# Deformable sampling: row coordinates spread over the partitions by DMA through DRAM instead of by TensorE, four PSUM banks, 24 of 72 points dense, finer order on VectorE

## The diff under test

It does five things in `layer3`. (1) The matmuls that spread the row coordinates, and their bank, are gone. SyncE instead stores the 128 x 24 coordinates of a tile to DRAM, transposed, one value of 4 bytes at a time (`lay`), and reads them back for three points at a time with a broadcast to all 128 partitions (`spreading`, 8 DMAs of 192 KB per tile), into two SBUF buffers; ScalarE reads those. (2) The bank that is free becomes a fourth bank for the sets. (3) 24 points are sampled densely instead of 21, so 48 are gathered instead of 51. (4) VectorE's order has a slot per product: one product, then one other piece of work; the weightings and sums, the steps of `points` and those of `windows` are split into parts (`offsets`, `places`, `shares`; `rows`, `crossed`) and dealt out over the 24 slots. (5) The entries of the gathers are computed ahead of the shares, and the order of TensorE, ScalarE and SyncE follows. The arithmetic per point is the same. The rest of the diff is the same steps under new names and in the new order.

```diff
-    SETS, BANKS = WINDOW_POINTS, 3
+    SETS, BANKS = WINDOW_POINTS, 4
...
-            ps_back, ps_corner, ps_wide = ms.psum("l3c_ps_back"), ms.psum("l3c_ps_corner"), ms.psum("l3c_ps_wide")
+            ps_back, ps_corner = ms.psum("l3c_ps_back"), ms.psum("l3c_ps_corner")
+            spread = [moe.cut(P, 3 * P), ms.sbuf("l3c_spread", [P, 3 * P])[:]]
+            heights = nc.dram_tensor("l3c_heights", (2, SETS, P), F32).ap()
+            laid, spread_in = ([ms.sem(f"l3c_{name}{k}") for k in range(2)] for name in ("laid", "spread_in"))
...
+            mix = Steps(ms.sem("l3c_mix"), ["wide0", "wide1", "weighted0", "wide2", "wide3", "wide4", "summed0", "wide5", "wide6", "wide7",
+                                            "wide8", "dense0", "wide9", "weighted1", "wide10", "summed1", "wide11", "wide12", "wide13", "wide14",
+                                            "weighted2", "wide15", "summed2", "wide16", "wide17", "dense1", "wide18", "weighted3", "wide19", "summed3",
+                                            "wide20", "weighted4", "wide21", "summed4", "wide22", "weighted5", "wide23", "extra", "joined", "summed5"])
...
-                    def body(n, k):
+                    def query_rows(n, k):
                         pe_q.need(sp, "query", n - 2)
-                        sp.dma_start(xp[:, k, :], tokens[:, bass.ds(P * n, P)]).then_inc(xp_loaded[k], 16)
-
-                    turns(sp, TILES, body)
+                        hold(sp, s)
+                        sp.dma_start(xp[:, k % 2, :], tokens[:, bass.ds(P * n, P)]).then_inc(xp_loaded[k % 2], 16)
+
+                    def lay(n, k):
+                        find.need(sp, "along_y", n)
+                        with nc.allow_non_contiguous_dma(reason="one value per token and point"):
+                            sp.dma_start(heights[k % 2].rearrange("n p -> p n"), along_y[:, k % 2, :]).then_inc(laid[k % 2], 16)
+
+                    def spreading(m):
+                        def body(n, k):
+                            if m == 0:
+                                sp.wait_ge(laid[k % 2], 16 * (n // 2) + 16)
+                                hold(sp, s)
+                            if m >= 2:
+                                act_hat.need(sp, f"apart{m - 2}", n)
+                            else:
+                                act_hat.need(sp, f"apart{m + TRIPLES - 2}", n - 1)
+                            rows = heights[k % 2, 3 * m:3 * m + 3, :].rearrange("n p -> (n p)").partition_broadcast(P)
+                            sp.dma_start(spread[m % 2], rows).then_inc(spread_in[m % 2], 16)
+                        return body
+
+                    skewed_turns(sp, TILES, [(0, query_rows)] + [(1, spreading(m)) for m in range(2, TRIPLES)] + [(0, lay), (0, spreading(0)), (0, spreading(1))], unroll=G)
...
-                            pe_sets.need(a, f"spread{m}", n)
+                            a.wait_ge(spread_in[m % 2], 16 * (TRIPLES // 2 * n + m // 2 + 1))
...
-                                last = a.activation(hats[:, (k + m) % 2, j, :], ps_wide[:, 0:3 * P], ACT.Abs, bias=slab_row[:, j:j + 1])
+                                last = a.activation(hats[:, m % 2, j, :], spread[m % 2], ACT.Abs, bias=slab_row[:, j:j + 1])
...
-                    skewed_turns(a, TILES, [(UNITS_LAG, tilted), (1, hat(1)), (UNITS_LAG, unit(0)), (1, hat(2)), (0, query), (UNITS_LAG, unit(1)),
-                                            (1, hat(3)), (1, hat(4)), (1, hat(5)), (2, turned), (1, hat(6)), (GATES_LAG, gates), (0, hat(0))], unroll=G)
+                    skewed_turns(a, TILES, [(UNITS_LAG, tilted), (1, hat(1)), (UNITS_LAG, unit(0)), (1, hat(2)), (0, query), (1, hat(3)), (UNITS_LAG, unit(1)),
+                                            (1, hat(4)), (1, hat(5)), (2, turned), (1, hat(6)), (1, hat(7)), (GATES_LAG, gates), (0, hat(0))], unroll=G)
...
-                    def spread(m):
-                        def body(n, k):
-                            if m > 0:
-                                act_hat.need(p, f"apart{m - 1}", n)
-                            else:
-                                act_hat.need(p, f"apart{TRIPLES - 1}", n - 1)
-                                find.need(p, "along_y", n)
-                            for i in range(3):
-                                one = along_y[:, k % 2, 3 * m + i:3 * m + i + 1].to_broadcast([P, P])
-                                last = p.matmul(ps_wide[:, i * P:(i + 1) * P], one, s.ident[:], start=True, stop=True)
-                            pe_sets.did(last, f"spread{m}")
-                        return body
...
-                                if m > 0:
+                                if number >= BANKS:
...
-                                    last = p.matmul(ps_set[i][:, 0:WIDE], hats[:, (k + m) % 2, j, i * P:(i + 1) * P], values, start=(j == 0), stop=(j == SLABS - 1))
+                                    last = p.matmul(ps_set[number % BANKS][:, 0:WIDE], hats[:, m % 2, j, i * P:(i + 1) * P], values, start=(j == 0), stop=(j == SLABS - 1))
...
-                    skewed_turns(p, TILES, [(UNITS_LAG, tilted), (1, spread(1)), (1, sets(0)), (0, query), (UNITS_LAG, bias), (UNITS_LAG, up(0)),
-                                            (1, spread(2)), (1, sets(1)), (UNITS_LAG, down(0)), (UNITS_LAG, up(1)), (1, spread(3)), (1, sets(2)),
-                                            (1, spread(4)), (1, sets(3)), (UNITS_LAG, down(1)), (1, spread(5)), (1, sets(4)), (2, turned),
-                                            (1, spread(6)), (1, sets(5)), (2, out), (1, sets(6)), (GATES_LAG, gates), (0, spread(0))], unroll=G)
+                    skewed_turns(p, TILES, [(UNITS_LAG, tilted), (1, sets(0)), (0, query), (UNITS_LAG, bias), (UNITS_LAG, up(0)),
+                                            (1, sets(1)), (UNITS_LAG, down(0)), (1, sets(2)), (UNITS_LAG, up(1)), (1, sets(3)),
+                                            (UNITS_LAG, down(1)), (1, sets(4)), (2, turned), (1, sets(5)), (2, out),
+                                            (1, sets(6)), (1, sets(7)), (GATES_LAG, gates)], unroll=G)
...
+                    def rows(n, k):
                         find.need(v, "weighted", n)
-                        near = place[:, 0:SETS, :]
-                        c(v.tensor_scalar(held, near, 0.0, float(W - 1), ALU.max, ALU.min), "held")
-                        c(v.tensor_tensor(beyond, near, held, ALU.subtract), "beyond")
-                        c(v.scalar_tensor_tensor(beyond, beyond, -1.0, beyond, ALU.mult, ALU.min), "beyond_abs")
-                        c(v.tensor_scalar(beyond, beyond, 1.0, 0.0, ALU.add, ALU.max), "kept")
-                        c(v.tensor_tensor(total, beyond[:, :, 0], beyond[:, :, 1], ALU.mult), "both")
-                        c(v.tensor_tensor(total, total, weight[:, 0:SETS], ALU.mult), "total")
-                        c(v.tensor_scalar(window, held[:, :, 0], 1.0 / WINDOW, -0.5, ALU.mult, ALU.add), "window_x")
-                        c(v.tensor_scalar(window, window, 0.0, ROUND, ALU.max, ALU.add), "window_up")
-                        c(v.tensor_scalar(window, window, -ROUND, None, ALU.add), "window")
-                        c(v.tensor_scalar(base, window, float(H), -float(WINDOWS * H // 2), ALU.mult, ALU.add), "base")
-                        pe_sets.need(v, f"spread{TRIPLES - 1}", n - 2)
-                        c(v.tensor_tensor(along_y[:, k % 2, :], base, held[:, :, 1], ALU.add), "along_y")
-                        c(v.scalar_tensor_tensor(along_x, window, -float(WINDOW), held[:, :, 0], ALU.mult, ALU.add), "along_x")
+                        step(v.tensor_scalar(held, place[:, 0:SETS, :], 0.0, float(W - 1), ALU.max, ALU.min), "held", n)
+                        step(v.tensor_scalar(window, held[:, :, 0], 1.0 / WINDOW, -0.5, ALU.mult, ALU.add), "window_x", n)
+                        step(v.tensor_scalar(window, window, 0.0, ROUND, ALU.max, ALU.add), "window_up", n)
+                        step(v.tensor_scalar(window, window, -ROUND, None, ALU.add), "window", n)
+                        step(v.tensor_scalar(base, window, float(H), -float(WINDOWS * H // 2), ALU.mult, ALU.add), "base", n)
+                        if not (isinstance(n, int) and n < 2):
+                            v.wait_ge(laid[k % 2], 16 * (n // 2))
+                        step(v.tensor_tensor(along_y[:, k % 2, :], base, held[:, :, 1], ALU.add), "along_y", n)
+                        step(v.scalar_tensor_tensor(along_x, window, -float(WINDOW), held[:, :, 0], ALU.mult, ALU.add), "along_x", n)
+
+                    def crossed(n, k):
...
-                    skewed_turns(v, TILES, [(1, corners), (1, wide(0)), (UNITS_LAG, bias), (1, mixed(0)), (0, points), (1, wide(1)), (UNITS_LAG, unit(0)),
-                                            (1, wide(2)), (1, mixed(1)), (0, windows), (1, wide(3)), (1, mixed(2)), (UNITS_LAG, unit(1)),
```

(11 more changed lines are left out.)

## The program it belongs to

```python
v = (x @ v_w + v_b).reshape(b_, h_, w_, G, C)            # G = 8, C = 32; pixels 4 x 64 x 64
deform = (x @ qd_w + qd_b).reshape(b_, h_, w_, G, K, 2)  # K = 9
scale = (x @ qs_w).reshape(b_, h_, w_, G, K, 1) + dscale
deform = (deform + prior) * jax.nn.sigmoid(scale) * MAX_SCALE
weights = (x @ qw_w + qw_b).reshape(b_, h_, w_, G, K)
px = ww + deform[..., 0]
py = hh + deform[..., 1]
samp = gather(y0, x0) * (wy0 * wx0)[..., None] + gather(y0, x0 + 1) * (wy0 * wx1)[..., None] \
     + gather(y0 + 1, x0) * (wy1 * wx0)[..., None] + gather(y0 + 1, x0 + 1) * (wy1 * wx1)[..., None]
out = jnp.einsum('bhwgkc,bhwgk->bhwgc', samp, weights).reshape(b_, h_, w_, G * C) @ out_w + out_b
```

## Where the time went without the edit

| what | value |
|---|---|
| time, median of 3 runs | 19710.69 us (19708.51 to 19712.88) |
| the profiled execution, its own time | 19706.6 us |
| its span on the core | 19704.9 us |
| busy, whole span | PE 14098.8 (72%), DVE 11075.5 (56%), ACT 5901.1 (30%), POOL 9014.0 (46%) |
| 14000 to 16000 us, a stretch of the sampling loop (30 tiles) | PE 1670.43, DVE 1412.62, ACT 895.12, POOL 1433.84 us busy; granted clock 0.92; DMA share 0.18 |
| whole chain of waits, by engine | PE 23%, DVE 9%, issue 7%, ACT 4%, POOL 1% |
| ScalarE for one group of three points | 4 Abs of 0.58 us (L2735), 1 Relu of 1.49 us (L2738) |
| one stretch of the chain of waits | 24 matmuls of L2784 (three points) in 5.82 us |
| GpSimd, one indirect DMA | 0.94 us (L2817), 2.5 us from issue to landing |
| DMA of 192 KB, `l3c_quads` | 3.4 us from issue to landing |

### Profiler output for the unedited kernel

The page is one execution under the profiler, slowest core; times in us unless marked ns, Lnnn a source line. Parts: engine busy times, 40 slices in busy tenths (PEclk is TensorE's granted clock), DMA queues, the critical chain, the costliest instruction groups (busy, mean ns, idle before and its releaser), DMA issues. The chain is left out here.

```text
span 19704.9 us, 252567 instructions
## 1 busy us (share of the span) xinstructions
PE 14098.8 (72%) x69742; PEld 10881.3 (55%) x69743; DVE 11075.5 (56%) x24669; ACT 5901.1 (30%) x9773; POOL 9014.0 (46%) x9539
## 2 busy tenths in 40 slices
PE   0184276236388788888598888888888888888887
PEld 0173132123255488888565666666666666666665
DVE  8922223540777633333313677777776776776776
ACT  0010121133232211111022244444444444444443
POOL 0000412211200077777400477777777777777775
PEclk9555598558698755555598999999999999999998
DMA  0051011111000111111001411111111111111111
GB/s 26 16 66 47 30 50 50 27 45 54 21 12 11 17 8 8 8 8 8 7 0 43 116 54 53 51 53 51 51 51 52 51 53 52 51 51 52 51 53 55
DMA packets 853668, 770.33 MB, mean 39 GB/s; under 512 B 341077, under 2 KB 724357, under 8 KB 851331
## 3 DMA queue, kind: packets, MB, share of 16 engines
q0 software_dynamic: 303648, 500.75, 10.4%
q1 hardware_dynamic: 548644, 251.65, 5.5%
q10 hardware_dynamic: 576, 8.39, 0.1%
HBM read 594.35 MB, written 166.27 MB: 39 GB/s over the span
## 5 line engine op out<-in xcount | busy, mean ns | idle before, releaser
L2784 PE MATMUL l3c_ps_set<-l3c_table,x_turned 128*128 (+1 forms) x21504 | 5931.6, 437 | 864.1 <-DVE x_turned L2907 777.2
L2784 PEld LDWEIGHTS l3c_ps_set<-l3c_table,x_turned 128*128 128x128 f32 x21504 | 4355.5, 206 | 2163.4 <-DVE x_turned L2907 734.6
L2817 POOL DMA_INDIRECT l3c_taps<-l3c_quads,l3c_entry_at x3456 | 3262.9, 944 | 1053.2 <-issue 1022.1
L2817 POOL DMA_INDIRECT x_turned<-l3c_quads,l3c_entry_at x3072 | 2906.6, 946 | 1360.6 <-issue 857.3
L2735 ACT ACTIVATE x_turned<-l3c_ps_wide,l3c_slab_row 128x384 f32<-128x384 f32 x3584 | 1786.2, 582 | 2352.5 <-PE l3c_ps_wide L2769 2303.2
L2301 POOL DMA_INDIRECT l2m_taken<-l2f_table,l2m_source x2192 | 2068.5, 944 | 708.0 <-issue 703.7
L2907 DVE TENSOR_TENSOR x_turned<-l3c_ps_set,x_turned 128x288 f32<-128x288 f32 x2688 | 1143.4, 453 | 1638.8 <-PE l3c_ps_set L2784 1595.5
L2738 ACT ACTIVATE x_turned<-x_turned 128x1536 f32<-128x1536 f32 x896 | 1330.5, 1485 | 28.3
L2393 PE MATMUL l2m_ps_dst<-l2f_at_dst,l2m_hot_t 128*128 x4400 | 979.7, 361 | 2.1 <-ACT l2m_hot_t L2370 2.0
L2393 PEld LDWEIGHTS l2m_ps_dst<-l2f_at_dst,l2m_hot_t 128*128 128x128 f32 x4400 | 971.8, 333 | 2.8 <-issue 2.6
L2401 PEld LDWEIGHTS l2m_ps_out<-l2m_message,l2m_hot 128*128 128x128 f32 x4384 | 968.9, 333 | 0.0
(11 more groups left out here) (648 smaller groups left out, 19890.1 us busy)
## 6 DMA issues: line engine op xcount, KB each, us to landing
l3c_taps<-l3c_quads,l3c_entry_at POOLq DMA_INDIRECT x3456, 2.5
l3c_quads<-l3p_corners SPq DMA_DIRECT2D x256, 192.0 KB, 3.4
x_turned<-l3c_quads,l3c_entry_at POOLq DMA_INDIRECT x3072
l2m_taken<-l2f_table,l2m_source POOLq DMA_INDIRECT x2192, 2.6
s_mix<-in_L_conv_weights SPq DMA_DIRECT2D x64, 512.0 KB, 10.0
l_slots<-l0z_empty SPq DMA_DIRECT2D x1, 18432.0 KB, 66.5
l0e_row<-l_slots SPq DMA_DIRECT2D x72, 256.0 KB, 2.8
l_results<-l0e_result SPq DMA_DIRECT2D x72, 256.0 KB, 2.4
```

What stands on the lines that cost most here:

```text
L2784: last = p.matmul(ps_set[i][:, 0:WIDE], hats[:, (k + m) % 2, j, i * P:(i + 1) * P], values, start=(j == 0), stop=(j == SLABS - 1))
L2817: q.indirect_dma_start(taps[g][:, j - gathered[g].start, :], None, quads, bass.IndirectOffsetOnAxis(ap=entry_at[:, k, j:j + 1], axis=0)).t ...
```

## Expected

TensorE, the fullest engine, was taken as the bound: 56.2 us work + 2.6 gates + 2.5 bank waits = 61.3 us a tile, 5.4 less; 128 x 5.4 = 690 us saved, so 19,020 us, range 18,650 to 19,500.

## Measured

Run time went down by 4.6%.

| | before | after |
|---|---|---|
| time, median | 19711.78 us (4 runs, 19708.51 to 19716.8) | 18813.63 us (4 runs, 18809.72 to 18814.49) |
| ratio | | 0.9544, 95% interval 0.9527 to 0.956 |
| span of the profiled execution | 19704.9 us | 18808.0 us |

A forecast was written before the change was run, and what follows sets the result against it.

The forecast's parts named there:

- What bounds the kernel before: Loop before the change: TensorE is fullest, 55.7 of 66.7 us a tile in matmuls, 11 idle, mostly waiting for VectorE's products.
- The order and the waits for banks: TensorE ahead of the sets: split order and fourth bank take most of 6.6 us of bank waits, leaving about 2.5.
- The forecast's 6.6 us: TensorE's idle time per tile ahead of the sets, nearly all waiting for VectorE's products to free one of three banks.
- VectorE's wait for the sigmoid: On VectorE: the wait of 3.8 us for the sigmoid gets other work ahead of it.
- TensorE's work stays at 56 us: TensorE per tile: 55.7 us, less 6.0 of spreading matmuls, plus 6.5 for three added sets, stays at about 56.2 us.
- the wait for the experts' gates: TensorE's idle time for the experts' gates: stays at 2.6 us a tile.
- two engines near 90% full: TensorE at about 56.2 us and VectorE near 52 us a tile: the reason for leaving about 2.5 us of bank waits.
- the 61.3 us of the forecast: Whole tile after the change: 56.2 of TensorE work + 2.6 for gates + 2.5 of bank waits, 5.4 us less than before.
- GpSimd falls to 48 x 0.94 = 45 us: GpSimd's gathers per tile: 48 at 0.94 us each, 45 us.
- The spreading by DMA: Takes away 6.0 us of spreading matmuls and 1.6 us of TensorE idle a tile; the transposed store takes 6 to 21 us.
- The 23 us: From coordinates to their first set: 12 sets of 1.94 us; broadcast and hats need 7, so 16 are left for the store.
- A store that holds up the other DMAs and makes the kernel slower: Strongest way to slower: store takes some 30 us or delays other DMAs; about 74 us a tile, 20,600 us; slower 0.19.

## Review

### Why the prediction was right, and where it was not

The forecast was 19,020 us, about 690 us saved, by taking idle time out of a loop that stays bound by TensorE. Measured were 18,814 us, 898 us saved. The direction and the source of the gain were right; what stops it was not, and part of why the number came out near is luck.

**The main cause.** Before, TensorE and VectorE waiting for each other set the time, 67.2 us a tile. The new order on VectorE and the spreading without matmuls made that loop faster than GpSimd's gathers, and those then set it: 48 gathers a tile, one each 1.25 us, make 60.0 us. With VectorE's old order put back alone the kernel takes 19,308 us, with the spreading matmuls put back 19,394 us. Three gathers more a tile, fetched into memory that nobody reads, cost 482 us, 1.26 us each, at the same pace (1599 gathers in 2000 us, as against 1600); in the kernel before, three gathers fewer changed nothing (ratio 0.9992, interval 0.9983 to 1.0002). Counted on GpSimd, the 7.2 us a tile are 67.2 - 63.7 = 3.5 us in which it had stood for VectorE and 3 x 1.25 = 3.7 us for the three gathers that the change turned into dense points; that is where the time went on that engine, not what each part of the change is worth. Over all 128 tiles, with the loop's start and end, it came to 7.0 us a tile.

**What bounds the kernel before: right.** TensorE and VectorE, waiting for each other, were named. With three gathers less a tile the old kernel took 19,706 us, against 19,721 us for the old kernel timed beside it, which the interval above does not tell from nothing. So GpSimd was not it, though with 51 x 1.25 = 63.7 of 67.2 us it stood close behind.

**The order and the waits for banks: right that the idle time goes, and it went further than forecast.** TensorE's wait for a free bank fell from 179.3 / 29.8 = 6.0 us a tile to 39.4 / 33.3 = 1.2 us (29.8 and 33.3 are the tiles in the 2000 us, from the counts of gathers); 2.5 us had been left for it. (The forecast's 6.6 us are all waits ahead of the sets, 0.6 of them for ScalarE.) With VectorE's old order of whole blocks put back, everything else as changed, the wait is 191.9 / 31.2 = 6.2 us again and the kernel takes 19,308 us. VectorE's wait for the sigmoid, forecast to be covered by other work, went the same way: 113.2 us of 2000 before, in no row of the changed kernel, 109.6 us with the old order put back. The prediction gave the credit to the order and the fourth bank together, and for the bank that was wrong. With three banks in place of four the kernel takes 18,820 us, the same, and TensorE's wait for a bank is 52.0 us of 2000 instead of 39.4. GpSimd could hide a small cost there; but with the spreading matmuls put back, where TensorE is the limit, three banks leave 7.7 us of that wait in 2000.

**TensorE's work stays at 56 us: mis-sized.** The sum took 45.8 us for 21 sets and added 3 / 21. Measured were 1765.28 / 33.3 = 53.0 us in all, 1608.6 / 33.3 = 48.3 us for 24 sets: the mean of one matmul of the sets fell from 437 to 412 ns, while the idle time went and the granted clock of the stretch rose from 0.92 to 0.95. The trace before had the hint. The same 24 matmuls of three points take different times in it:

```profile
15012.62 7.78 PE l3c_ps_set L2784 x24
15021.29 5.82 PE l3c_ps_set L2784 x24
15037.95 9.13 PE l3c_ps_set L2784 x24
```

The first follow a wait of 3.76 us for a bank, and the granted clock over them is 0.78; the second follow without a wait, at 1.00, the higher of the clock's two levels; the third follow two waits for ScalarE, 2.17 and 0.81 us, at 0.66. So a wait of TensorE cost, beside its own length, 2.0 us of slower matmuls behind it in the one place and 3.3 us in the other, which the forecast left out when it priced the waits and when it priced the added sets at the mean, 45.8 / 7 = 6.5 us for three points.

In the other direction, the wait for the experts' gates did not stay at 2.6 us but was 157.0 / 33.3 = 4.7 us a tile. VectorE was put near 52 us a tile with its gaps; it was busy 47.8 us, 80%, so two engines near 90% full, the reason for the 2.5 us left for banks, were not there. With 15 of the 48 gathers left out the kernel takes 18,744 us, about 0.5 us a tile less, so the next limit stands at some 59.5 us, not at the 61.3 us of the forecast. It is a loop of TensorE, VectorE and the transposed store: the store is 13.5% of the chain of waits in 2000 us of that run.

**GpSimd falls to 48 x 0.94 = 45 us: the step that failed.** The price was the busy time of a gather; the engine takes the next one 1.25 us after the one before, so a tile costs 60.0 us. The trace before showed it: 0.30 us of "issue" idle time ahead of nearly every gather, in a loop of 67 us that held 51 x 1.25 = 63.7 us of gathers. That the forecast of 61.3 us a tile was not spoiled by this is luck: it lay above the limit that it had missed. In TensorE's own terms the forecast was 56.2 of work, 2.6 for the gates and 2.5 for banks; measured were 53.0, 4.7 and 1.2, with 1.1 us of other waits, 60.0 in all, so a work term 3.2 us too high and waits too low partly cancel, and how long TensorE waited was in the end set by GpSimd. The other 0.5 us of the difference comes from a tile of before read as 66.7 us, where 1518 / 51 gathers in 2000 us give 67.2. The Trainium skill (Perfetto Trace Analysis, Identifying the Most-Contended Engine) looks for the engine with the highest occupancy, with GpSimd judged by its occupancy percentage and TensorE's headroom by its arithmetic or the busy share of its weight loads, not of its matmuls. Here the measurement decides otherwise: GpSimd at 76% occupancy was the limit, beside VectorE at 80% and TensorE with 68% of weight loads (88% of matmuls).

**The spreading by DMA: right in cost, and necessary.** The spreading matmuls and their waits for ScalarE had been put at 7.6 us a tile for seven groups of three points. With them put back (eight groups, three banks, the new order kept) they take (220.4 + 52.0) / 30.8 = 8.8 us, the kernel takes 19,394 us, 581 us more, and TensorE is 92% busy. The transposed store was put at 6 to 21 us. Where it lies on the chain of waits it took 14.5 to 16.9 us in the changed kernel, and 15.4 to 19.3 us with 15 gathers left out. The Trainium skill (DMA: Bandwidth & Descriptors, Rules for kernel authors) has a non-contiguous last dimension lowered to one descriptor per element; the trace agrees, since the packets under 512 B in 2000 us rise from 24,752 to 132,619, some 3,150 more a tile for the 3072 values of the store. The 23 us that were counted from the coordinates to their first set are just used up. In the tile whose store was issued at 15033.35 us, the first broadcast was issued 15.3 us later, ScalarE began the hats 4.3 us after that and took 3.6 us, and TensorE's first set began 23.5 us after the store, having waited 1.4 us for its hats. ScalarE waits 131.3 / 33.3 = 3.9 us a tile for the broadcast behind the store, and TensorE 0.6 us for the hats; with the gathers thinned to 33 the store is 6% of the whole chain and TensorE waits 46.1 us of 2000 for hats.

**A store that holds up the other DMAs and makes the kernel slower: half of it came.** The store does hold up gathers. One that was issued 5.3 us after a store (14898.75 us) had been issued landed 11.11 us later, at 14915.11 us, 0.6 us after the broadcast that waits for the store could be issued:

```profile
14904.00 11.11 DMA l3c_taps<-l3c_quads,l3c_entry_at
```

In the kernel before, the landing times of gathers in the profile are 2.4 to 3.5 us. VectorE's waits for gathers rose from 26 us to 364 us over the whole kernel. They cost no time here, since GpSimd went on issuing at its pace and set the time. The feared tile, held up by a store of 30 us, did not come; how much slower the store could be was not tried.

**Neither large part alone gives the whole gain.** Undoing the order costs 495 us, undoing the DMA spreading 581 us, together more than the 898 us. Either one undone lifts the loop of TensorE and VectorE above GpSimd's 60.0 us, to 64.2 and 65.0 us a tile. Both parts act on that loop, and both kernels still have the 24 dense points, so the 898 us cannot be shared out between them; no run here does that. The 24 points matter through the gathers: 51 of them take 63.7 us of GpSimd a tile, and with three added to the changed kernel it takes 19,296 us. That run had the 24 dense points too; the new order and the DMA spreading with 21 dense points were not run, and the entries of the gathers computed ahead of the shares were not tried alone.

### What to carry to other kernels

Price an engine that issues many small things by the distance from start to start, not by the busy time of one; idle time put down to "issue" that repeats before each instruction, as the 0.30 us did here, belongs to the instruction. Before summing what an engine's idle time is worth, list what each other engine would need per tile with all waits gone: the gain ends at the largest of these. Mean durations read from a stretch with much idle time can be those of a lower clock (437 ns at 0.92, 412 ns at 0.95), and shrink when the idle time goes.

### What the runs showed of the hardware that was not expected

GpSimd's indirect DMA kept its pace of 1.25 us at both loads of the DMA engines that were seen: 0.30 us of issue and 0.94 to 0.95 us busy at a DMA share of 0.18 (before) and of 0.54 (after). The share itself trebled with one store of 12 KB in 4-byte pieces and eight broadcasts of 192 KB more a tile. The gathers' own queue moved about as much in 2000 us (99.56 and 104.87 MB) and yet its packets took 17.3% of the DMA engines' time before and 34.4% after: beside the store and the broadcasts the same bytes take twice as long, and GpSimd's issuing shows nothing of it.
